# First rows normalised by two engines, and the first step of a graph-attention kernel in another order

**Profiler page.** One profiled execution on the slowest core, in us unless ns is written; L12 is line 12 of the kernel. 1 busy time (PEld: TensorE's weight loads), 2 busy tenths in 40 slices (PEclk: granted clock), 3 DMA queues, 4 the chain that ended last, 5 costly groups with the idle time before them and its releaser, 6 DMA issues.

```text
span 482.1 us, 9612 instructions
## 1 busy us (share of the span) xinstructions
PE 447.6 (93%) x2998; PEld 268.2 (56%) x2998; DVE 417.9 (87%) x1025; ACT 352.9 (73%) x870; POOL 231.6 (48%) x400
## 2 busy tenths in 40 slices
PE   6988899999999999999999999999999999999163
PEld 3544656565656565565656565656556565655031
DVE  2689598999999999999999999999999999878462
ACT  3637879879696969697887969696969788493620
POOL 0112836364647454463636464645445364442642
PEclk9999899999999999999999999999999999999675
DMA  7813535879696979698867967696968687525335
GB/s 258 272 35 72 180 63 152 137 157 176 149 195 156 183 179 182 114 208 129 196 145 160 186 142 184 156 196 163 163 152 190 130 166 117 83 43 82 62 35 163
DMA packets 144425, 71.22 MB, mean 148 GB/s; under 512 B 110713, under 2 KB 144386, under 8 KB 144386
## 3 DMA queue, kind: packets, MB, share of 16 engines
q1 hardware_dynamic: 136976, 59.73, 53.3%
q0 software_dynamic: 7392, 11.01, 15.3%
q10 hardware_dynamic: 18, 0.00, 0.0%
HBM read 19.88 MB, written 23.59 MB: 90 GB/s over the span
## 4 chain that ended last, share of the span: by engine, by line
PE 80%; DVE 6%; issue 4%; ACT 4%; DMA 3%; POOL 2%; SPq 0%; POOLq 0%; DVEq 0%; ACTq 0%
PE ps L562 78%; PE ps L512 2%; DMA y<-y 1%; ACT ex L800 1%; DVE st L979 1%; ACT ex L822 1%; DMA w_in<-L_gnn_W 1%; DVE y_lo L1114 1%; DVE xl L996 1%; DMA xt_lo<-xl 1%; DMA ft_hl<-f_hl 1%; ACT xh L830 1%; PE ps L522 1%; POOL rs L1409 1%; ACT ps L822 0%
## 5 line engine op out<-in xcount | busy, mean ns | idle before, releaser
L562 PE MATMUL ps<-yw_hi,xt_hi 128*128 128x385 f16 (+1 forms) x384 | 125.5, 327 | 2.4 <-DMA xt_lo<-xl 1.8
L562 PE MATMUL ps<-yw_lo,xt_hi 128*128 128x385 f16 (+1 forms) x384 | 125.1, 326 | 0.0
L562 PE MATMUL ps<-yw_hi,xt_lo 128*128 128x385 f16 (+1 forms) x384 | 125.1, 326 | 0.0
L800 ACT ACTIVATE ex<-masked,ebias,k_att 128x128 f32<-128x128 f32 x192 | 91.9, 482 | 10.8 <-DVE ebias L1170 7.7
L1114 DVE TENSOR_TENSOR y_lo<-ps,y_hi 128x384 f16<-128x384 f32 (+1 forms) x128 | 66.9, 545 | 5.3 <-ACT y_hi L795 3.2
L795 ACT ACTIVATE y_hi<-ps 128x384 f16<-128x384 f32 (+1 forms) x128 | 58.0, 480 | 10.8 <-PE ps L562 10.8
L1406 POOL TENSOR_SCALAR ve<-mv 128x4 f32<-128x4 f32 (+1 forms) x33 | 11.8, 358 | 107.4 <-DVE mv L989 99.6
L838 ACT ACTIVATE q_hi<-ps,c_s 128x512 f16<-128x512 f32 x48 | 33.0, 687 | 40.3 <-PE ps L562 40.3
L1502 POOL TENSOR_TENSOR x_t<-x_t,b 128x384 f32<-128x384 f32 x64 | 61.9, 1001 | 0.6 <-DVE b L1102 0.6
L1441 POOL TENSOR_TENSOR u<-ex 128x128 f32<-128x128 f32 x64 | 27.1, 447 | 65.7 <-ACT ex L800 65.7
L562 PE MATMUL ps<-xt_lo,a_hi 128*128 128x512 f16 x144 | 54.6, 379 | 0.0
(11 more groups left out here) (134 smaller groups left out, 1013.4 us busy)
## 6 DMA issues: line engine op xcount, KB each, us to landing
x_t<-x SPq DMA_DIRECT2D x16, 768.0 KB, 6.6
out<-brow SPq DMA_DIRECT2D x14, 768.0 KB, 4.6
out<-w_in POOLq DMA_DIRECT2D x14, 768.0 KB, 7.3
adj_t<-adj SPq DMA_DIRECT2D x16, 256.0 KB, 3.2
w_in<-L_gnn_W SPq DMA_DIRECT2D x6, 192.0 KB, 3.6
w_in<-L_gnn_W SPq DMA_DIRECT2D x2, 576.0 KB, 8.9
out<-w_in SPq DMA_DIRECT2D x1, 768.0 KB, 3.7
out<-w_in SPq DMA_DIRECT2D x4, 192.0 KB, 1.9
```

What stands on the lines that cost most here:

```text
L562: mm = pe.matmul(acc, st, mv, start=(opens and n == 0), stop=(closes and n == len(pairs) - 1))
L800: ins = nc.scalar.activation(ex[:, kind, i], masked[:, kind, i], ACT.Exp, bias=ebias[:, kind, i:i + 1], scale=k_att[:], accum_out=esum[:, ...
```

**Timings so far.**

| what | before |
|---|---|
| time, median of three | 483.75 us |
| the profiled execution: its own time, and its span | 483.75 us, 482.1 us |
| TensorE matmul busy | 447.6 us (93%) |
| VectorE busy | 417.9 us (87%) |
| ScalarE busy | 352.9 us (73%) |
| GpSimd busy | 231.6 us (48%) |
| mean granted TensorE clock | 0.969 |
| VectorE busy from 35 to 50 us | 4.90 + 4.66 + 4.93 of 15 us |
| VectorE busy from 60 to 70 us | 10.00 of 10 us |
| TensorE busy from 0 to 100 us | 89.40 of 100 us |

**Task.**

```python
def _L0_gnn_ref(x, section_mask_full, sentence_mask_full, W1, b1, W2, b2, W3, b3, W4, b4):
    ...
    q = x @ W1.T + b1
    k = x @ W2.T + b2
    att = jnp.einsum('bnd,bmd->bnm', q, k) / 28.0
    dia_att = jax.nn.softmax(jnp.where(mask0, NEG, att), axis=2)
    prior_att = jax.nn.softmax(jnp.where(mask0, NEG, 2.0 * sec + 4.0 * sen), axis=2)
    fusion_att = jax.nn.softmax(jnp.where(mask0, NEG, dia_att * prior_att), axis=2)
    g_x1 = jnp.einsum('bnm,bmd->bnd', fusion_att, x) @ W3.T + b3
    no_self_att = jax.nn.softmax(jnp.where(mask1, NEG, att), axis=2)
    g_x2 = jnp.einsum('bnm,bmd->bnd', no_self_att, g_x1) @ W4.T + b4
    return g_x1 + g_x2
...
x = x + _L0_gnn_ref(_layernorm(x, axis=-1), adj, adj, L0_gnn_W1, ...)
x = x + _L0_ffn_ref(_layernorm(x, axis=-1), L0_ffn_weight_t, L0_ffn_bias)
```

**Change tried.** The first four graphs are normalised two by ScalarE and two by GpSimd, and their low parts are made two by VectorE and two by GpSimd; the low parts of the second four graphs are shared in the same way. The first half of the normalisation stands ahead of the last weight copy on ScalarE. Seven small constants and the sum of the biases go from VectorE to GpSimd. The value-bias product goes behind the q units and writes another bank. In step 0 several operations stand in another order on ScalarE, VectorE and GpSimd. The early normalised rows lie in `x1` rather than in `ex`.

```diff
@@ TensorE
             def value_biases():
-                pe.wait_ge(y_lo_done[FIRST[3]], 1)
+                pe.wait_ge(y_lo_done[FIRST[7]], 1)
                 for k in range(C):
-                    mm = pe.matmul(s_bank[:, 0:D], bwide[:, 1, k, :], w4t[:, k, :], start=(k == 0), stop=(k == C - 1))
+                    mm = pe.matmul(ring_w[3][:, 0:D], bwide[:, 1, k, :], w4t[:, k, :], start=(k == 0), stop=(k == C - 1))
...
                     y_unit(t, half, n)
-                value_biases()
                 pe.wait_ge(a_ready, 1)
...
                     q_unit(half, j)
                 if is_first(t):
-                    pe.wait_ge(prep_sb, 3 + 4 * C)
+                    pe.wait_ge(y_lo_done[FIRST[3]], 1)
+                    value_biases()
@@ ScalarE
-                for i in range(C):
+                for i in range(C - 1):
                     copy(y32[:, i, D:2 * D])
-                x_norm(first, 0)
+                x_norm(first, 0, (0, G // 2))
+                copy(y32[:, C - 1, D:2 * D])
+                act.wait_ge(xn_half, 1)
                 x_high(first, 0)
...
                 y_high(t, half, FIRST[4])
+                bounds(t, half)
                 x_norm(t, 1)
                 y_high(t, half, FIRST[5])
                 x_high(t, 1)
                 y_high(t, half, FIRST[6])
-                bounds(t, half)
                 y_high(t, half, FIRST[7])
+                q_high(t, 0)
+                exp_prior(t)
+                q_high(t, 1)
+                q_high(t, 2)
                 value_biases()
-                for j in range(C):
-                    q_high(t, j)
-                exp_prior(t)
                 x_norm(t, 2)
@@ VectorE
-                x_low(first, 0)
+                x_low(first, 0, (0, G // 2))
...
             def first_step(t, half):
                 y_low(t, half, FIRST[0])
+                keeps(t, half)
                 for i in range(G):
                     stats1(t, 0, 1, i)
                 means1(t, 1)
                 y_low(t, half, FIRST[1])
                 y_low(t, half, FIRST[2])
-                score_scales()
-                keeps(t, half)
+                column_bias()
                 y_low(t, half, FIRST[3])
                 a_low()
+                prior(t, half)
                 y_low(t, half, FIRST[4])
+                prior_maxima(t)
                 y_low(t, half, FIRST[5])
-                x_low(t, 1)
+                x_low(t, 1, (0, G // 2))
                 y_low(t, half, FIRST[6])
-                for i in range(G):
-                    stats1(t, 0, 2, i)
+                y_low(t, half, FIRST[7])
+                stats1(t, 0, 2, 0)
+                stats1(t, 0, 2, 1)
+                q_low(t, 0)
+                stats1(t, 0, 2, 2)
+                stats1(t, 0, 2, 3)
                 means1(t, 2)
-                y_low(t, half, FIRST[7])
-                prior(t, half)
-                prior_maxima(t)
-                for j in range(C):
-                    q_low(t, j)
-                bias_sum()
+                q_low(t, 1)
+                q_low(t, 2)
                 masked_scores(t)
@@ GpSimd
+            def x_low_half(t, ahead):
+                pool.wait_ge(xh_done, t + (ahead + 1))
+                pool.wait_ge(xt_lo_in, landed(t, ahead))
+                for i in range(G // 2, G):
+                    ins = nc.gpsimd.tensor_tensor(xl[:, :, i], xn_of(t, ahead)[:, i].rearrange("p (c m) -> p c m", c=C),
+                                                  xh[:, :, i], ALU.subtract)
+                ins.then_inc(xl_half, 1)
+            def first_half(t):
+                pool.wait_ge(ident_ready, 1)
+                pool.wait_ge(nm1_done, 1)
+                for i in range(G // 2, G):
+                    ins = nc.gpsimd.tensor_scalar(xn_of(t, 0)[:, i], x_t[:, 0, i], rs1[:, i:i + 1], nm1[:, i:i + 1],
+                                                  ALU.mult, ALU.add)
+                ins.then_inc(xn_half, 1)
+                pool.wait_ge(xn_half, 1)
+                x_low_half(t, 0)
+            def bias_sum():
+                pool.wait_ge(prep_sb, 3 + 4 * C)
+                pool.wait_ge(b_loaded, 16 * 3)
+                nc.gpsimd.tensor_tensor(b34[:], b3w4[:], brow[:, 0, :], ALU.add).then_inc(b3_added, 1)
+                pool.wait_ge(b3_added, 1)
+                nc.gpsimd.tensor_tensor(b34[:], b34[:], brow[:, 1, :], ALU.add).then_inc(b34_ready, 1)
...
-                if t.peeled and t.value == 0:
+                if is_first(t):
+                    constants()
                     coefficients1(t, 1)
...
+                if is_first(t):
+                    pool.wait_ge(scales_ready, 1)
+                    prior_terms(t)
+                    x_low_half(t, 1)
+                    row_terms(t, half)
                     coefficients1(t, 2)
-                if t.peeled and t.value == 0:
-                    pool.wait_ge(scales_ready, 1)
-                row_terms(t, half)
-                prior_terms(t)
-                if t.peeled and t.value == 0:
+                    bias_sum()
                     pool.wait_ge(b34_ready, 1)
                     x_bias(t, quarter, 0)
```

More of the change, by code:

```diff
@@ L232, in build @@
         a_scale_ready = sem("a_scale_ready")
+        c_ready = sem("c_ready")
         scales_ready = sem("scales_ready")
@@ L235, in build @@
         a_ready = sem("a_ready")
+        b3_added = sem("b3_added")
         b34_ready = sem("b34_ready")
@@ L249, in build @@
         xl_done = sem("xl_done")
+        xn_half = sem("xn_half")
+        xl_half = sem("xl_half")
         xt_hi_in = sem("xt_hi_in")
@@ L353, in xn_of @@
             early = t.peeled and t.value + ahead < 2
-            return ex[:].rearrange("p k g m -> p (k g m)").rearrange("p (g d) -> p g d", g=G) if early else xn
+            return x1[:, 1] if early else xn
         def within(t, ahead):
@@ L416, in normalised_t @@
                 sp.wait_ge(ident_ready, 1)
+                if made is xl_done and t.peeled and t.value < 1:
+                    sp.wait_ge(xl_half, t + 2)
                 sp.wait_ge(made, t + 2)
@@ L649, in ys @@
                         pe.wait_ge(y_lo_done[FIRST[4 + n]], t + 0)
+                        if n == 3:
+                            pe.wait_ge(prep_sb, 3 + 4 * C)
                     y_unit(t, half, n)
@@ L766, in value_biases @@
                 act.wait_ge(prep_pe, 3 + 4 * C)
-                nc.scalar.activation(b3w4[:], s_bank[:, 0:D], ACT.Copy).then_inc(prep_sb, 1)
+                nc.scalar.activation(b3w4[:], ring_w[3][:, 0:D], ACT.Copy).then_inc(prep_sb, 1)
             def weights_high():
@@ L785, in bounds @@
                 act.wait_ge(keep_done, t + 1)
+                if is_first(t):
+                    act.wait_ge(scales_ready, 1)
                 act.wait_ge(both_masked, t + 0)
@@ L811, in exps_att, with x_norm @@
                 exps(t, kind)
-            def x_norm(t, ahead):
+            def x_norm(t, ahead, graphs=(0, G)):
                 act.wait_ge(nm1_done, t + (ahead + 1))
                 act.wait_ge(xl_done, t + ahead)
+                if is_first(t) and ahead == 1:
+                    act.wait_ge(xl_half, 1)
                 if ahead == 2:
@@ L820, in x_norm @@
                         act.wait_ge(q_lo_done[j], t + 1)
-                for i in range(G):
+                for i in range(*graphs):
                     ins = nc.scalar.activation(xn_of(t, ahead)[:, i], x_t[:, x_slot(t, ahead), i], ACT.Identity,
@@ L835, in q_high @@
                 act.wait_ge(q_ps[j], t + 1)
+                if is_first(t):
+                    act.wait_ge(c_ready, 1)
                 if j == 0:
@@ L852, in exp_prior @@
                 act.wait_ge(pbias_done, t + 1)
-                if is_first(t):
-                    act.wait_ge(xl_done, 2)
                 act.wait_ge(u_done, t + 0)
@@ L990, in means1, with x_low @@
                 ins.then_inc(mv1_done, 1)
-            def x_low(t, ahead):
+            def x_low(t, ahead, graphs=(0, G)):
+                lo, hi = graphs
                 dve.wait_ge(xh_done, t + (ahead + 1))
                 dve.wait_ge(xt_lo_in, landed(t, ahead))
-                nc.vector.tensor_tensor(xl[:].rearrange("p c g m -> p g c m"),
-                                        xn_of(t, ahead).rearrange("p g (c m) -> p g c m", c=C),
-                                        xh[:].rearrange("p c g m -> p g c m"), ALU.subtract
+                nc.vector.tensor_tensor(xl[:].rearrange("p c g m -> p g c m")[:, lo:hi],
+                                        xn_of(t, ahead).rearrange("p g (c m) -> p g c m", c=C)[:, lo:hi],
+                                        xh[:].rearrange("p c g m -> p g c m")[:, lo:hi], ALU.subtract
                                         ).then_inc(xl_done, 1)
@@ L1075, in prep, with column_bias @@
                                                ).then_inc(v_ready, 1)
-            def score_scales():
-                pow_a, rpow_a = pow2[:, BY_A:BY_A + 1], rpow2[:, BY_A:BY_A + 1]
```

(63 more changed lines are left out.)

**Predicted.** Limits: the chain to the first y product, then VectorE, nearly full from 35 to 50 us. Scores 3.0 us sooner plus clock 1.5 made 4.5 us; after step 1's give-back, 3.8 remained: 480.0 us, range 477.5 to 482.5.

**Effect.** Change in run time: +0.94%.

The changed kernel takes 487.88 us (median of eight, 486.33 to 490.02) against 483.26 us (482.32 to 485.43) for the kernel before. The ratio is 1.0094, with a 95% interval of 1.007 to 1.0119: about 4.6 us slower, where about 3.8 us faster was forecast.

The account below looks back on a forecast made before the run.

Parts of the forecast that it names:

- Only the first 60 us change.: Whole kernel: the change alters time only in the first 60 us; 3 to 4.5 us remain gained, taken as 3.8.
- The way to the slower side: Steps 0 and 1: GpSimd at half pace beside a full VectorE, step 1's start loses more than won: 486 us; no own chance.
- The first y product 1.7 us sooner: Ahead of step 0: first y product gains 1.7 us, limited by TensorE's float32 products ending at 24.7 us.
- The division of the normalisation: Ahead of step 0: normalising two graphs instead of four on ScalarE takes away 1.25 of 2.50 us and starts sooner.
- The transposed low part: Ahead of the first y product: it should land about 1.8 us sooner than 26.34 us.
- The q units 2.9 us and the scores 3.0 us sooner: Step 0: value-bias product (2.12 us) leaves the q units' way; VectorE loses scalars and half a subtraction; gains include the 1.7.
- The clock: Ahead of step 0's scores: wait falls from 2.92 to under 1 us, avoiding the fall to 0.67, worth some 1.5 us.
- Part given back in step 1: Step 1: GpSimd's bias additions follow a 2 us bias sum, end only 2.4 us sooner, delaying exponentials; of 4.5, 3.8 us remains.

**Why the prediction was wrong: an instruction fetch 180 us behind the change.**

**Main cause.** The change makes VectorE's list 9 instructions shorter ahead of its loop of 314 instructions, so in the compiled program the loop begins at instruction 329 and not at 338. That puts its start ahead of a border at 332 between two blocks of instructions. At the loop's one jump back, at 235.1 us, VectorE then stands for 2.84 and 3.29 us while instructions are fetched, and all engines behind it; 5.3 us are lost in two steps, more than the change gains. It was shown from both sides. With 11 or 8 empty operations put ahead of the loop, the changed kernel took 482.37 and 482.38 us, for 484.05 us of the kernel before (ratios of 0.9963, 0.994 to 0.9986, and of 0.9978, 0.9957 to 1.0). With 8 behind the loop it took 489.23 us, 1.1% more. The kernel before, with only the constants and the bias sum moved to GpSimd so that its loop began at 328, took 491.55 us, 1.4% more, of which the step behind the jump had 6.5 us, with two such gaps of 3.15 and 4.57 us on VectorE.

All eight kernels side by side; a packet is one of 8,192 bytes on the instruction queue between 230 and 335 us:

| kernel | VectorE's loop | step behind the jump | packets |
|---|---|---|---|
| before | 338 to 651 | 26.1 us | 0 |
| before, two instructions fewer ahead of the loop | 336 to 649 | 26.1 us | 0 |
| before, 20 empty operations ahead | 358 to 671 | 26.1 us | 0 |
| changed, 11 empty operations ahead | 340 to 653 | 26.1 us | 0 |
| changed, 8 empty operations ahead | 337 to 650 | 26.1 us | 0 |
| changed | 329 to 642 | 31.01 us | 5 |
| changed, 8 empty operations behind | 329 to 642 | 33.29 us | 5 |
| before, constants and bias sum on GpSimd | 328 to 641 | 32.61 us | 5 |

The place of the border is read from the traces: in the changed kernel and in the last one, whose loops begin one instruction apart, the second gap comes ahead of the same instruction, 332. A packet of 8,192 bytes is 128 instructions of 64 bytes, so borders lie at 332, 460 and 588, and the packets fit that: in the changed kernel two of them start as VectorE is at instruction 460 in either pass, and at 602 and 595. The queue serves other engines too, and its rows don't name the engine. With these borders the five loops that did not stall lie in three blocks (332 to 715) and the three that did in four, as their first three or four instructions lie ahead of 332. The border comes from two of the stalled kernels; the five without a gap were not used for it.

The Trainium skill, "Runtime: NRT & Kernel Launch", section "Instruction fetch mechanics", has such a rule: blocks of 256 instructions, two held, a fetch when a branch leaves them. The runs agree that a jump back to instructions no longer held costs a fetch; the packets measured on this queue have 128 instructions. No run here tells how many blocks beyond three are held.

**"Only the first 60 us change."** This is the step that failed. Nothing in the loop was edited, and the prediction put what a shorter list ahead of the loop costs inside it at nothing, without a reason; it was 5.3 us. The way to the slower side that the prediction did name, GpSimd at half its pace beside a full VectorE in step 0 and 1, did not come: at 74 us the kernel was 1.82 us ahead. That its 486 us lie near the measured 487.88 us is luck.

**The first y product 1.7 us sooner.** Mis-sized: 0.3 us (26.16 for 26.48). From the first weight product (9.24 and 9.26 us) to the first y product it is 16.92 us for 17.22; the four traces with the divided normalisation have 16.44 to 16.97 us, so 0.3 to 0.8 us. The division of the normalisation itself went as reckoned (1.29 us on ScalarE and 1.31 us on GpSimd beside it, for 2.50 us). But VectorE's list puts its scale chain, which ended at 21.06 us, ahead of the low part, and the half of the subtraction took VectorE 1.56 us, not half of 1.77 us, while GpSimd did the other half. The transposed low part landed 0.32 us sooner (26.02 for 26.34 us), not 1.8. The other limit of this step moved as well: TensorE's float32 products, taken to end at 24.7 us, ended at 25.91 us in this execution (23.92 and 24.30 us in those with 11 and 8 empty operations ahead of the loop), so that here even an earlier transfer would not have given 1.7 us.

**The q units 2.9 us and the scores 3.0 us sooner.** 1.15 and 1.58 us: the mechanism held, since the value-bias product ran behind the q units at 45.07 us and TensorE then waited 0.96 us for the low part of the a weights, as forecast. What is missing in the scores is the 1.4 us that the front end did not give; the q units miss 0.4 us more.

**The clock.** Right. The wait ahead of the scores was 0.54 us rather than 2.92, the granted clock stayed at 1.00 (2.4 GHz) from 50 to 55 us rather than 0.67 (1.2 GHz for a part of it), and the lead grew from 1.58 us at the start of the scores to 2.88 us at the masking: 1.3 us, forecast 1.5.

**Part given back in step 1.** Right in kind, and somewhat larger: 1.06 us (2.88 to 1.82) rather than 0.7. GpSimd's eight bias additions ended at 58.28 us, 0.3 us later than before where 2.4 us sooner was forecast, since the bias sum, 2.1 us, now runs ahead of them on GpSimd, and the chain is the one forecast:

```profile
ACT fexp L863 <- POOL u L1445: 1.5, 1, 1.5
DVE f L1218 <- ACT fexp L863: 1.1, 1, 1.1
```

So the change alone is worth 1.8 us in the trace, where 3.8 us were forecast, and the timed runs with 11 empty operations ahead, which put the loop back behind the border, agree: 484.05 - 482.37 = 1.7 us.

**What to carry to other kernels.**

When an edit ahead of a loop changes the number of instructions of an engine, compare the step behind the jump back as well as the edited stretch: put a once-a-step operation of both kernels side by side, and look for "issue" gaps and for more packets on the instruction queue. VectorE's loop of 314 instructions here lost 5 us by beginning 9 instructions earlier, and a few empty operations in idle time ahead of it both tested this and cured it. Take such positions from the compiled program: the numbers that the program's source suggests count waits that are merged away, and with them three control runs (8 and 20 empty operations ahead of the loop, and two instructions fewer) were forecast wrongly. Without that control a change that gains 1.7 us is thrown away as one that costs 4.6.

**What the runs showed of the hardware.**

- A jump back to instructions no longer held cost VectorE two gaps of 2.84 and 3.29 us (in two other kernels 3.25 and 3.93 us, 3.15 and 4.57 us by the timeline), each ending 1.7 to 2.0 us behind the start of a packet on the instruction queue, with five packets in the second pass of the loop. In the five kernels whose loop began behind the border at 332, no instruction packet shows between 230 and 335 us.
- The packets that this queue (q14) carries behind the start of the program have 8,192 bytes, 128 instructions of 64 bytes; a loop of 314 instructions ran its second pass without a fetch when it lay in three such blocks, and with five when it lay in four.
- The same VectorE subtraction (768 elements a partition) took 1.56 us while GpSimd subtracted the other half, and 0.96 us in step 0, where GpSimd began only behind it. The traces with the 8 and 11 empty operations ahead of the loop have 1.66 and 1.67 us beside GpSimd, and 0.96 us alone. Dividing such work between the two brought 0.2 us of 1.77 us.

The changed kernel, VectorE beside GpSimd, then alone:

```profile
20.07 1.78 POOL L1506 TENSOR_TENSOR xl<-x,xh 128x384 f16<-128x384 f32 x2 [3.31 <-issue]
...
21.10 1.56 DVE L1012 TENSOR_TENSOR xl<-x,xh 128x768 f16<-128x768 f32 x1
...
41.48 0.96 DVE L1012 TENSOR_TENSOR xl<-x,xh 128x768 f16<-128x768 f32 x1
42.51 1.78 POOL L1506 TENSOR_TENSOR xl<-x,xh 128x384 f16<-128x384 f32 x2
```
